# Six-layer local attention: every step of the hand-set instruction order gets its own place

## The diff under test

The table of beats gets one entry for each step of each part, of each unit, of each value product and of each of the three gated and down products, where one offset had served them all. The feed-forward's steps are given as beats of the layer and no longer as offsets from "ffn". The yields read the new entries. Instructions, operands, buffers and waits stay; only the order in which each engine's instructions stand is another.

```diff
--- before.py
+++ after.py
@@ -621,11 +621,24 @@
 
 
 WINDOW_BEATS = {
-    "period": 53.78, "lag": 19.52, "part": 2.52, "qk": 4.37, "square": 0.62, "ss": 1.92, "rnorm": 2.86, "hat": 3.02, "cos": 4.66,
-    "sin": 6.3, "rot": 7.03, "turn": 7.11, "turned": 8.46, "values": 2.25, "next_values": 2.85, "v_copy": 1.8, "unit0": 11.95,
-    "unit1": 16.52, "unit2": 21.23, "unit3": 25.83, "max": 1.95, "exp": 2.99, "sum": 3.64, "norm": 5.61, "p_turn": 5.98, "p_copy": 7.57,
-    "av": 8.53, "o_copy": 10.4, "out0": 32.51, "out1": 37.73, "ffn": 39.82, "centre": 0.48, "y1": -8.38, "ln_square": 2.91, "var": 2.84,
-    "rstd": 6.12, "ln_norm": 6.77, "up": 7.48, "gelu": 10.11, "gated": 9.46, "down": 9.61, "y2": 13.93, "table": 2.33, "move": -26.19,
+    "period": 53.94, "lag": 19.17, "qk0": -0.85, "turn0": 5.8, "square0": 1.07, "rnorm0": 3.08, "turned0": 8.64, "ss0": 2.32,
+    "hat0": 3.84, "cos0": 5.28, "sin0": 5.14, "qk1": -0.62, "turn1": 8.55, "square1": 5, "rnorm1": 6.26, "turned1": 11.83, "ss1": 5.27,
+    "hat1": 5.88, "cos1": 7.53, "rot1": 9.41, "sin1": 5.84, "qk2": 4.39, "turn2": 12.19, "square2": 6.99, "rnorm2": 7.79,
+    "turned2": 15.77, "ss2": 7.27, "hat2": 8.12, "cos2": 10.84, "sin2": 8.7, "qk3": 5.58, "turn3": 13.27, "square3": 8.52, "rnorm3": 9.8,
+    "turned3": 17.51, "ss3": 8.33, "hat3": 9.89, "cos3": 16.22, "rot3": 14.75, "sin3": 10.09, "qk4": 7.42, "turn4": 15.36,
+    "square4": 10.68, "rnorm4": 13.66, "turned4": 18.47, "ss4": 11.69, "hat4": 13.91, "cos4": 16.82, "sin4": 14.85, "qk5": 9.41,
+    "turn5": 19.01, "square5": 13.93, "rnorm5": 13.34, "turned5": 20.27, "ss5": 14.7, "hat5": 17.3, "cos5": 17.62, "rot5": 19.56,
+    "sin5": 15.28, "qk6": 13.57, "turn6": 21.13, "square6": 17.89, "rnorm6": 17.62, "turned6": 23.29, "ss6": 17.92, "hat6": 19.41,
+    "cos6": 20.15, "sin6": 18.21, "qk7": 16.36, "turn7": 24.54, "square7": 19.34, "rnorm7": 20.72, "turned7": 26.52, "ss7": 21.12,
+    "hat7": 22.59, "cos7": -0.74, "rot7": 24.29, "sin7": 20.17, "score0": 10.58, "p_turn0": 17.88, "av0": 19.24, "exp0": 17.29,
+    "p_copy0": 19.1, "o_copy0": 23.09, "max0": 14.75, "sum0": 17.53, "norm0": 14.86, "score1": 13.78, "p_turn1": 22.02, "av1": 24.6,
+    "exp1": 18.98, "p_copy1": 25.19, "o_copy1": 27.71, "max1": 18.71, "sum1": 20.25, "norm1": 18.78, "score2": 19.78, "p_turn2": 26.73,
+    "av2": 29.36, "exp2": 26.19, "p_copy2": 30.24, "o_copy2": 35.3, "max2": 23.21, "sum2": 27.17, "norm2": 27.64, "score3": 24.79,
+    "p_turn3": 29.85, "av3": 34.03, "exp3": 31.19, "p_copy3": 33.17, "o_copy3": 37.23, "max3": 30.6, "sum3": 32.47, "norm3": 30.86,
+    "values0": 2.09, "v_copy0": 5.8, "values1": 4.63, "v_copy1": 7.55, "values2": 7.16, "v_copy2": 10.42, "values3": 9.23,
+    "v_copy3": 12.16, "out0": 32.02, "out1": 37.22, "ffn": 40.65, "centre": 40.62, "y1": 44.72, "ln_square": 43.48, "var": 42.26,
+    "rstd": 46.04, "ln_norm": 48.02, "up": 47.6, "gelu": 51.78, "y2": 54.31, "gated0": 51.81, "gated1": 19.91, "gated2": 41.34,
+    "down0": 50.46, "down1": 42.81, "down2": 40.41, "table": 2.16, "move": -14.67,
 }
...
         PARTS, UNITS = 4 * CH, 2 * CH
         UP = (2, 3, 0)
-        PART = [WINDOW_BEATS["part"] * n for n in range(PARTS)]
-        UNIT = [WINDOW_BEATS[f"unit{u}"] for u in range(UNITS)]
         B = WINDOW_BEATS
 
...
-                yield self.beat(l, PART[n - 2] + B["qk"] if n >= 2 else 0.5 * n)
+                yield self.beat(l, B[f"qk{n}"])
...
-                yield self.beat(l, PART[n] + B["turn"])
+                yield self.beat(l, B[f"turn{n}"])
...
-                yield self.beat(l, UNIT[u])
+                yield self.beat(l, B[f"score{u}"])
...
                 for j, (f0, fn) in enumerate(DI_CHUNKS):
-                    yield self.beat(l, B["ffn"] + B["down"] + j)
+                    yield self.beat(l, B[f"down{j}"])
                     e.wait_ge(*self.gated.of(l, j))
                     m = e.matmul(self.B[1][:, 0:T], w.w_2[0:fn, k, j, :], self.h[0:fn, j, :], start=j == 0, stop=j == 2)
                 m.then_inc(self.down.sem, 1)
...
-                yield self.beat(l, B["ffn"] + B["gelu"])
+                yield self.beat(l, B["gelu"])
...
-                yield self.beat(l, B["ffn"] + B["y1"])
+                yield self.beat(l, B["y1"])
                 e.tensor_tensor(self.y1[:, :], self.B[0][:, 0:T], self.y, ALU.add).then_inc(self.y1_done.sem, 1)
...
                 for j, (f0, fn) in enumerate(DI_CHUNKS):
-                    yield self.beat(l, B["ffn"] + B["gated"] + j)
+                    yield self.beat(l, B[f"gated{j}"])
                     e.wait_ge(*self.gelu.of(l, j))
                     e.scalar_tensor_tensor(self.h[0:fn, j, :], self.B[UP[j]][0:fn, 0:T], cols[0:fn, 3 + j:4 + j], self.ge[0:fn, j, :],
                                            ALU.add, ALU.mult).then_inc(self.gated.sem, 1)
...
         def load_next(e, l):
-            yield streams[1].beat(l, B["ffn"] + B["y2"] + 1)
+            yield streams[1].beat(l, B["y2"] + 1)
             for s in streams:
```

More of the change, by code:

```diff
@@ L773, in project_values @@
                     ch, hf = m // 2, m % 2
-                    yield self.beat(l, B["values"] + B["next_values"] * m)
+                    yield self.beat(l, B[f"values{m}"])
                     if m:
@@ L798, in attend @@
                 m.then_inc(self.score.sem, 1)
-                yield self.beat(l, UNIT[u] + B["p_turn"])
+                yield self.beat(l, B[f"p_turn{u}"])
                 e.wait_ge(*self.norm.of(l, u))
@@ L805, in attend @@
                 m.then_inc(self.p_turn.sem, 1)
-                yield self.beat(l, UNIT[u] + B["av"])
+                yield self.beat(l, B[f"av{u}"])
                 e.wait_ge(*self.p_copied.of(l, u))
@@ L830, in feed_forward @@
                     m.then_inc(self.out.sem, 1)
-                yield self.beat(l, B["ffn"] + B["centre"])
+                yield self.beat(l, B["centre"])
                 e.wait_ge(*self.shifted.of(l))
                 e.matmul(self.B[1][:, 0:T], g.centred[:, :], self.xs[:, :], start=True, stop=True).then_inc(self.centre.sem, 1)
-                yield self.beat(l, B["ffn"] + B["var"])
+                yield self.beat(l, B["var"])
                 e.wait_ge(*self.square.of(l))
                 e.matmul(self.B[2][:, 0:T], g.mean_of[:, :], self.lnb[:, 0, :], start=True, stop=True).then_inc(self.var.sem, 1)
-                yield self.beat(l, B["ffn"] + B["up"])
+                yield self.beat(l, B["up"])
                 e.wait_ge(*self.affine.of(l))
@@ L856, in part_on_scalar @@
                 t, x, j = n // 4, n // 2 % 2, n % 2
-                yield self.beat(l, PART[n] + B["square"])
+                yield self.beat(l, B[f"square{n}"])
                 e.wait_ge(*self.qk.of(l, n))
@@ L861, in part_on_scalar @@
                 e.activation(self.sq[:, n % 2, :], self.B[n % 2][:, :], ACT.Square).then_inc(self.squared.sem, 1)
-                yield self.beat(l, PART[n] + B["rnorm"])
+                yield self.beat(l, B[f"rnorm{n}"])
                 rn = self.rn[:, n % 2, :]
@@ L867, in part_on_scalar @@
                 e.activation(rn, rn, ACT.Exp, scale=-0.5).then_inc(self.rnorm.sem, 1)
-                yield self.beat(l, PART[n] + B["turned"])
+                yield self.beat(l, B[f"turned{n}"])
                 e.wait_ge(*self.turn.of(l, n))
@@ L880, in values_on_scalar @@
                     ch, hf = m // 2, m % 2
-                    yield self.beat(l, B["values"] + B["v_copy"] + B["next_values"] * m)
+                    yield self.beat(l, B[f"v_copy{m}"])
                     e.wait_ge(*self.values.of(l, m))
@@ L887, in unit_on_scalar @@
                 pr = self.pr[:, u % 2, :, :]
-                yield self.beat(l, UNIT[u] + B["exp"])
+                yield self.beat(l, B[f"exp{u}"])
                 e.wait_ge(*self.less.of(l, u))
                 e.activation(pr, pr, ACT.Exp).then_inc(self.exp.sem, 1)
-                yield self.beat(l, UNIT[u] + B["p_copy"])
+                yield self.beat(l, B[f"p_copy{u}"])
                 e.wait_ge(*self.p_turn.of(l, u))
@@ L899, in unit_on_scalar @@
                 a.then_inc(self.p_copied.sem, 1)
-                yield self.beat(l, UNIT[u] + B["o_copy"])
+                yield self.beat(l, B[f"o_copy{u}"])
                 e.wait_ge(*self.av.of(l, u))
@@ L906, in feed_forward_on_scalar @@
                 rstd = self.lnb[:, 1, :]
-                yield self.beat(l, B["ffn"] + B["ln_square"])
+                yield self.beat(l, B["ln_square"])
                 e.wait_ge(*self.centre.of(l))
                 e.activation(self.lnb[:, 0, :], self.B[1][:, 0:T], ACT.Square).then_inc(self.square.sem, 1)
-                yield self.beat(l, B["ffn"] + B["rstd"])
+                yield self.beat(l, B["rstd"])
                 e.wait_ge(*self.var.of(l))
@@ L930, in part_on_vector @@
                 ss, hat, ra = self.ss[:, n % 2, :], self.hat[:, n % 2, :, :], self.ra[:, n % 2, :, :]
-                yield self.beat(l, PART[n] + B["ss"])
```

(21 more changed lines are left out.)

## What the kernel has to compute

```python
def shift_tokens(t):                      # half of the features come from the token before
    a, s = jnp.split(t, 2, -1)
    s = jnp.pad(s, ((0, 0), (1, 0), (0, 0)))[:, :-1]
    return jnp.concatenate([a, s], -1)

def attn_layer(x, Wqkv, qs, ksc, Wo):     # 16 heads of 64, window 32
    qkv = x @ Wqkv
    q, k, v = jnp.split(qkv, 3, -1)
    ...
    q = l2norm(q) * qs
    k = l2norm(k) * ksc
    ...
    q = q * cos * scale + rotate_half(q) * sin * scale
    inv = 1.0 / scale
    k = k * cos * inv + rotate_half(k) * sin * inv
    out = local_attention(q, k, v)        # each query sees its own and the previous window of 32
    out = out.transpose(0, 2, 1, 3).reshape(b, n, INNER)
    return out @ Wo

def ffn_layer(x, g, bln, W1, b1, W2, b2):
    mu = x.mean(-1, keepdims=True)
    var = ((x - mu) ** 2).mean(-1, keepdims=True)
    xn = (x - mu) / jnp.sqrt(var + 1e-05) * g + bln
    hg = xn @ W1 + b1
    a, gate = jnp.split(hg, 2, -1)
    return a * jax.nn.gelu(gate, approximate=False) @ W2 + b2

for i in range(DEPTH):                    # DEPTH = 6
    x = attn_layer(shift_tokens(x), Wqkv[i], q_scale[i], k_scale[i], Wo[i]) + x
    x = ffn_layer(shift_tokens(x), ln_g[i], ln_b[i], W1[i], b1[i], W2[i], b2[i]) + x
```

## Where the time went without the edit

| | before |
|---|---|
| median of 3 runs | 818.68 us (817.12 to 829.04) |
| profiled execution, its own time | 814.84 us |
| its span, slowest core (8 cores) | 813.1 us (807.9 to 813.1) |
| TensorE busy | 698.7 us, 86% |
| TensorE weight loads | 489.5 us, 60% |
| VectorE busy | 583.4 us, 72% |
| ScalarE busy | 523.9 us, 64% |
| GpSimd busy | 392.6 us, 48% |
| last addition of the six-layer block starts | 535.7 us |

### One profiled run, no edit

The page is one execution under the profiler, slowest core; times in us unless marked ns, Lnnn a source line. Parts: engine busy times, 40 slices in busy tenths (PEclk is TensorE's granted clock), DMA queues, the critical chain, the costliest instruction groups (busy, mean ns, idle before and its releaser), DMA issues. The chain is left out here.

```text
span 813.1 us, 19721 instructions; the slowest of 8 cores (807.9 to 813.1 us)
## 1 busy us (share of the span) xinstructions
PE 698.7 (86%) x7717; PEld 489.5 (60%) x7765; DVE 583.4 (72%) x1174; ACT 523.9 (64%) x1167; POOL 392.6 (48%) x517
## 2 busy tenths in 40 slices
PE   6878999899989898999899899767899876999973
PEld 4754676567656665675577567645666754455751
DVE  3558886997789778968895999334669639687155
ACT  3326777776768666776677777657469448576632
POOL 2607764575557555746673767157470079312000
PEclk9798999999999999999999999996999587799996
DMA  8402010114012300321050101030020010500000
GB/s 233 136 16 66 2 48 2 47 40 147 1 47 72 115 23 25 109 78 46 2 166 21 46 3 48 2 104 2 0 85 2 1 56 13 114 19 8 7 2 13
DMA packets 19405, 39.91 MB, mean 49 GB/s; under 512 B 6888, under 2 KB 13032, under 8 KB 17136
## 3 DMA queue, kind: packets, MB, share of 16 engines
q1 hardware_dynamic: 19312, 38.64, 16.6%
HBM read 24.21 MB, written 0.26 MB: 30 GB/s over the span
## 5 line engine op out<-in xcount | busy, mean ns | idle before, releaser
L1015 POOL TENSOR_TENSOR wb_work<-wb_work,wb_tab 128x256 f32<-128x256 f32 x192 | 158.6, 850 | 54.9 <-DVE wb_work L941 54.4
L762 PE MATMUL bank<-wb_w_qkv,wb_ysh 128*128 128x512 f32 x192 | 103.8, 624 | 5.2 <-DVE wb_ysh L1085 3.6
L1020 POOL TENSOR_TENSOR wb_work<-wb_work 128x512 f32<-128x512 f32 x48 | 63.3, 1320 | 75.3 <-DVE wb_work L949 74.4
L861 ACT ACTIVATE wb_work<-bank 128x512 f32<-128x512 f32 x96 | 56.9, 593 | 57.8 <-PE bank L762 57.3
L949 DVE TENSOR_TENSOR wb_work<-wb_work,wb_tab 128x512 f32<-128x512 f32 x96 | 81.5, 849 | 0.2
L768 PEld LDWEIGHTS bank<-ident,wb_work 128*128 128x128 f32 x384 | 44.7, 141 | 50.6 <-DVE wb_work L954 26.5
L1026 POOL TENSOR_TENSOR wb_pr<-wb_pr,wb_den 128x512 f32<-128x512 f32 x48 | 50.0, 1043 | 50.8 <-DVE wb_den L971 50.8
L935 DVE TENSOR_REDUCE wb_ss<-wb_work 128x8 f32<-128x512 f32 x96 | 65.2, 679 | 12.0 <-ACT wb_work L861 11.9
L941 DVE SCALAR_TENSOR_TENSOR wb_work<-wb_rn,bank 128x512 f32<-128x512 f32 x96 | 65.1, 678 | 10.2 <-ACT wb_rn L867 8.1
L796 PE MATMUL bank<-wb_kt,wb_qt 64*32 64x64 f32 x3072 | 56.2, 225 | 16.6 <-issue 6.8
L768 PE MATMUL bank<-ident,wb_work 128*128 128x128 f32 x384 | 59.8, 278 | 9.2 <-DVE wb_work L954 9.2
(11 more groups left out here) (461 smaller groups left out, 1675.4 us busy)
## 6 DMA issues: line engine op xcount, KB each, us to landing
wb_w_qkv<-in_L_ffn_Wqkv SPq DMA_DIRECT2D x6, 1536.0 KB, 9.1
wb_vs<-wb_v SPq DMA_DIRECT2D x12, 768.0 KB, 5.2
wb_w_o<-in_wb_wo SPq DMA_DIRECT2D x6, 512.0 KB, 9.6
sk_operands<-sk_PQ SPq DMA_DIRECT2D x4, 512.0 KB, 7.4
wb_w<-in_L_ffn_W SPq DMA_DIRECT2D x6, 341.0 KB, 9.8
wb_vs<-wb_v SPq DMA_DIRECT2D x12, 128.0 KB, 5.8
wb_w<-in_wb_w SPq DMA_DIRECT2D x6, 192.0 KB, 9.7
nh_k_heads<-nh_k SPq DMA_DIRECT2D x56, 16.0 KB, 1.8
```

The costliest lines, as they stand in the source:

```text
L762: e.matmul(self.B[n % 2][:, :], self.ysh[:, 128 * t:128 * t + 128], w.w_qkv[:, l % 2, f:f + 512], start=True, stop=True).then_inc(self.qk. ...
L861: e.activation(self.sq[:, n % 2, :], self.B[n % 2][:, :], ACT.Square).then_inc(self.squared.sem, 1)
L1015: a = e.tensor_tensor(rb[:, :, o:o + 32], hat[:, :, s:s + 32], tab[:, l % 2, 2 * j + 1, t:t + 1, o:o + 32].to_broadcast([128, 8, 32]), ALU ...
L1020: e.tensor_tensor(ra, ra, rb, ALU.add).then_inc(self.rotated[0].sem, 1)
```

## Forecast, written ahead of the run

TensorE was taken to set the pace in the six-layer block, with only its 50.7 us idle open to change. Winning back 7 us gave 818.7 - 7 = 811.7, about 812 us, range 797 to 826.

## Measured

The edit saved 2.8% of the run time.

| | before | after |
|---|---|---|
| median of 4 runs | 818.35 us (817.12 to 829.04) | 796.01 us (795.12 to 811.46) |
| ratio after/before | | 0.9722, 95% interval 0.9693 to 0.9751 |
| span by core | 807.9 to 813.1 us | 785.3 to 793.6 us |
| VectorE busy | 583.4 us | 574.8 us |
| GpSimd busy | 392.6 us | 398.8 us |

The kernel became 22 us faster, 2.8%, and all of it lies in the six-layer block: the stages behind it took 277.0 us before and 280.0 us after on the slowest core.

The account below looks back on a forecast made before the run.

Parts of the forecast that it names:

- no engine would be starved by one chain: Six-layer block: TensorE waits 3.6 us for rotated keys, VectorE 7.4 us for exponentials and 7.2 us for scores, no single chain.
- the gain lies in TensorE's idle time: Six-layer block, summed over six windows: the change can touch only TensorE's 50.7 us idle, part of it first fill and last drain.
- TensorE's 427 us of work as fixed: Six-layer block: no instruction is added or removed and every wait stays, so the 427 us of work cannot change.
- one in seven idle microseconds, 7 us: TensorE in the six-layer block: the finer order wins back about one in seven of the idle microseconds, 7 us.
- The idle time itself, 50.7 us: TensorE's idle time over six windows of the six-layer block, 478.00 - 427.27 = 50.7 us.
- the largest piece was TensorE's 28.2 us before its down products: End of the feed-forward: TensorE stands 28.2 us in 34 waits on VectorE's gated products, the largest named piece of idle time.
- the 3.6 us set beside them for the rotated keys: Middle of the block: TensorE also waits 3.6 us for the rotated keys, a smaller piece of its idle time.
- The strongest way to the other side: Twelve feed-forwards: adjacent down products add two 476 ns gaps each, 11 us on TensorE, about 830 us; over 2% slower: 0.06.

## Review

### Why the direction was right and the size and the range were wrong

**The main cause.** The new order saves about 22 us because TensorE, which sets the pace, waits less for what the other engines make. On core 5 its idle time in the six-layer block fell from 37.4 to 21.3 us and its busy time from 436.9 to 426.8 us, the matmuls being the same. The waits of its transposes for the rotated keys fell from 34.5 to 13.1 us, those of the down products for the gated ones from 27.8 to 1.0 us, while those of the mask products for the copied keys rose from 5.9 to 33.5 us. No part of the order that was tried carries the gain by itself. With TensorE alone back in its old order the cores took 818.8 us in the mean against 813.1 before (on dies that kept their clock), with VectorE alone back the kernel took 905.15 us (ratio 1.108 to before), with only the parts and values at their new places 950.59 us (1.151), and with only the attention units at their old places 990.17 us (1.198). ScalarE and GpSimd were not tried alone. Each engine runs what it was given in its order. Where a consumer is written early on TensorE and its producer late on VectorE, everything behind the consumer stands too: with only the parts new, the transposes waited 145.2 us for rotated keys. The Trainium skill has this in "PSUM — Partial Sum Buffer" (section "Engine vs sequencer instructions"): the queues of ScalarE, VectorE and GpSimd are strict FIFO, and matmuls start in program order. The trace agrees, by those 145.2 us.

**What of it could be named.** Two of VectorE's cosine products in each layer and stream now stand behind the next parts' normalisations. Put back alone, the kernel took 808.38 us, ratio 0.9842 (0.9802 to 0.9882) against 0.9722 of the change, about 1.2% of the time before; the mean span of the cores, on dies that kept their clock, grew from 789.8 to 800.2 us, and the mean of a cosine product went from 753 ns to 847 ns. The hand-over at the end of the feed-forward (GELU, gated and down products) put back alone cost 3.4 us of that span. Both put back cost 12.2 of the 23.3 us that these cores had gained (813.1 to 789.8). Which moves hold the other 11.1 us was not isolated. The waits for rotated keys stayed at 12.4 us with both put back, so that rest goes with the sooner rotated keys; that it comes from them is argued, not shown.

**The forecast that no engine would be starved by one chain and that the gain lies in TensorE's idle time: half right.** Of core 5's 26 us, 16.0 came out of idle time. But the forecast took TensorE's 427 us of work as fixed, and 10.1 us came out of that. The down products show how: 72 of them, busy 22.5 us before and 17.8 us after on core 5. Their mean went from 413 to 381 ns, so their durations add up to 29.7 and 27.4 us, and the busy time, which counts overlapped time once, stood 7.2 and 9.6 us below that. So about half of the 4.7 us is more overlap between products that follow one another without a break, and half is shorter recorded durations. For the other lines (the projections went from 103.8 to 100.8 us on the slowest core) this reason is argued only.

**The forecast that one in seven idle microseconds, 7 us, would be won: this is the step that failed.** It was a share without a row behind it. Measured on core 5, 16.0 of 37.4 us of idle time went, three in seven. The idle time itself, 50.7 us on the slowest core, was overstated by about 13 us: that trace lacks the 48 mask products, and the cores whose traces have them show 34.7 to 36.7 us in the block where this one shows 48.2. The range, 797 to 826 us, missed 796.01 us by 1 us: nothing in it stood for the 10.1 us of busy time.

**The forecast that the largest piece was TensorE's 28.2 us before its down products: neither its rank nor its worth was right.** The 28.2 us count weight loads and matmuls over the whole block; the 3.6 us set beside them for the rotated keys count matmuls alone, from 222 to 460 us. Counted in the same way the rotated keys cost more, on the slowest core:

```profile
  DVE wb_work L954: 35.7, 46
```

That wait fell to 12.6 us there. Of the wait before the down products 1.0 us is left after the change. But with that hand-over alone put into the old order, the same waits also vanished (0.9 us) and the kernel took 821.68 us against 820.63. TensorE arrived sooner at the scores and waited there for the copied keys, 30.9 us instead of 5.9 on core 5. A wait removed on TensorE, which runs 92% busy (436.85 of 474.20 us), was worth only what the next producer could follow.

**The strongest way to the other side, three down products each waiting for its own gated product: did not happen.** The gated products stand together on VectorE as well, ahead of the point at which TensorE comes to the down products.

The cheaper cosine products did not pay by themselves: with only the two moved in the old order they took 782 ns and the kernel 828.77 us, 1.0% slower, and TensorE waited 45.4 us for the rotated keys instead of 34.5. So the 9.2 us that VectorE saves are not the gain; what the two moves bring in the new order, cheaper products or earlier normalisations, is not separated.

### What to carry to other kernels

Judge a change of order by all engines at once: list for each engine the new sequence beside the old one, and look for consumers that moved ahead while their producer did not, since such half-moves cost from under 1 to some 20% here where the whole brought 2.8%. Put a price on idle time only after checking that the trace has every instruction (compare weight loads with matmuls), compare waits only when they are counted over the same window and the same instructions, and allow for busy time to shrink as well, here by matmuls that followed without a break and by VectorE products that no longer ran against GpSimd's. A step that others wait for should be tried in both orders: the same two moves cost 1.0% in the old surroundings and brought 1.2% in the new ones.

### What was not expected of the hardware

- The same VectorE product of two on-chip operands took 680 to 1247 ns in the kernel before, with nothing changed but what ran beside it on GpSimd, and its mean over 96 followed VectorE's order: 844 to 857 ns in the runs that kept or restored the old places of those two products, 747 to 763 ns in the runs with VectorE in the new order up to the hand-over, 782 ns with the two moved in the old order, and 801 and 833 ns in the two runs that mixed new and old families of steps.
- 72 down products took 22.5 us of TensorE's busy time when spaced and 17.8 us when together, 4.7 us less for the same matmuls.
- With only the parts and values at their new places the block grew from 474 to 608 us on core 5, TensorE being idle for 607.60 - 467.74 = 139.9 us of it.
